# Where TensorE waits for the first weight chunks of a layer, and when GpSimd starts a chunk's split

### What is the reference?

```python
for i in range(DEPTH):                                    # 4 layers
    h = _ln(x, ln1_g[i], ln1_b[i])
    qkv = h @ w_qkv[i]                                    # 256 x 3072
    q, k, v = jnp.split(qkv, 3, axis=-1)
    x = _mha(_heads(q), _heads(k), _heads(v)) @ w_sa_o[i] + b_sa_o[i] + x
    ...                                                   # cross-attention, then feed-forward
```

### What does the change do?

The waits of TensorE for the first three low chunks of a layer (and, in layer 0, for one chunk loaded at the start) move from the heads of slots 1, 2, 3 and 5 to the product that reads the chunk: the q and k product of slots 1 and 5, the output product of pair 0 in slot 2, and the value product of slot 3. In batches 1 to 7 of a layer the first of the four pieces of a chunk (high of its first half) moves from between the two normalisations of slot 0 to the end of slot 0. The other three pieces stay.

```diff
-A_PIECES = {0: (0,), 1: (1,), 3: (2,), 4: (3,)}
+A_PIECES = {1: (1,), 3: (2,), 4: (3,)}
+A_PIECES_END = {0: (0,)}
...
             elif new:
+                if mode == "first" and s == 1 and a.l == 0:
+                    pe.wait_ge(w_lo, 3)
+                if mode == "first" and s == 5:
+                    pe.wait_ge(w_lo, a.l * PER_LAYER + NA_HIGH + 3)
                 a_qk_pe(pe, (s + 1) % NPAIR, a.uses + s + 1, a.lns + (2 if s == 7 else 1))
...
-                if p == 4 and mode == "first":
-                    pe.wait_ge(w_lo, a.l * PER_LAYER + NA_HIGH + 4)
+                if p in (0, 4) and mode == "first":
+                    pe.wait_ge(w_lo, a.l * PER_LAYER + NA_HIGH + (4 if p else 1))
...
             if new and s in A_V and not (s == 7 and mode == "last"):
+                if mode == "first" and s == 3:
+                    pe.wait_ge(w_lo, a.l * PER_LAYER + NA_HIGH + 2)
                 a_v_pe(pe, A_V[s], a.vuses + A_VNTH[s], a.lns + (2 if s == 7 else 1))
...
             if mode == "first":
                 for i in LOW_LO_END[l > 0].get(s, ()):
                     low_lo(pool, l, i)
-                for i in A_PIECES_FIRST_END.get(s, ()):
+            if new:
+                for i in (A_PIECES_FIRST_END if mode == "first" else A_PIECES_END).get(s, ()):
                     split_piece(pool, W1, b * CH, l * PER_LAYER + b + NA_HIGH + NA_LOW, i)
...
-                need = {2: 1, 3: 2, 5: 3}
-
                 def a_slot(a, s, mode, b):
-                    if mode == "first" and s == 1 and l == 0:
-                        pe.wait_ge(w_lo, 3)
-                    if mode == "first" and s in need:
-                        pe.wait_ge(w_lo, l * PER_LAYER + NA_HIGH + need[s])
                     a_slot_pe(pe, a, s, mode, None, At(pe, l - 1, B, 2) if l and s == 0 and mode == "first" else None)
```

### What did one profiled run look like?

The page is one execution under the profiler, slowest core; times in us unless marked ns, Lnnn a source line. Parts: engine busy times, 40 slices in busy tenths (PEclk is TensorE's granted clock), DMA queues, the critical chain, the costliest instruction groups (busy, mean ns, idle before and its releaser), DMA issues.

```text
span 3221.9 us, 80365 instructions
## 1 busy us (share of the span) xinstructions
PE 3077.0 (96%) x25640; PEld 2904.5 (90%) x25640; DVE 2570.2 (80%) x6090; ACT 2385.6 (74%) x7928; POOL 2203.9 (68%) x2686
## 2 busy tenths in 40 slices
PE   7999999999999999999999999999999999999898
PEld 6888899998898899999888889999888899999776
DVE  5778888877788788877788878887788888887677
ACT  5777788855777788864778778873788778883555
POOL 6767767777777767777776766777777766777211
PEclk9999999999999999999999999999999999999999
DMA  2000001101000001101100001100100001110200
GB/s 98 14 13 13 7 22 37 32 24 39 21 13 7 13 17 36 32 24 32 34 7 13 7 18 30 39 22 28 39 14 9 11 14 29 32 34 27 80 14 14
DMA packets 94534, 81.15 MB, mean 25 GB/s; under 512 B 76864, under 2 KB 80960, under 8 KB 94272
## 3 DMA queue, kind: packets, MB, share of 16 engines
q1 hardware_dynamic: 92400, 76.23, 8.5%
q10 hardware_dynamic: 1872, 1.62, 0.2%
HBM read 55.26 MB, written 2.10 MB: 18 GB/s over the span
## 4 chain that ended last, share of the span: by engine, by line
PE 70%; ACT 9%; issue 7%; DVE 7%; POOL 4%; DMA 1%; ACTq 0%; POOLq 0%; SPq 0%; DVEq 0%
PE sc L555 7%; PE pj L264 6%; PE pt L538 5%; PE pj L265 4%; PE pj L266 4%; PE pv L264 4%; PE pv L266 3%; PE pv L265 3%; PE po L264 3%; PE pt L937 3%; PE po L265 3%; PE po L266 3%; PE pv L528 3%; PE sc L264 3%; PE sc L266 3%
## 5 line engine op out<-in xcount | busy, mean ns | idle before, releaser
L787 POOL TENSOR_TENSOR prob<-prob,rsum 128x512 f32<-128x512 f32 x512 | 535.5, 1046 | 381.7 <-DVE rsum L695 381.6
L629 ACT ACTIVATE prob<-sc,nmax 128x256 f32<-128x256 f32 x1024 | 477.3, 476 | 220.9 <-DVE nmax L690 220.7
L699 DVE TENSOR_TENSOR ptl<-pt,pth 128x512 fp32r<-128x512 f32 x512 | 352.9, 689 | 139.4 <-ACT pth L615 131.2
L776 POOL TENSOR_TENSOR otl<-otr,oth 128x256 fp32r<-128x256 f32 x512 | 378.2, 739 | 40.2
L690 DVE TENSOR_REDUCE nmax<-sc 128x2 f32<-128x512 f32 x512 | 351.1, 686 | 65.4 <-PE sc L555 57.5
L771 POOL TENSOR_TENSOR oth<-otr,ones 128x256 fp32r<-128x256 f32 x512 | 342.1, 668 | 53.1 <-DVE otr L709 51.1
L615 ACT ACTIVATE pth<-pt 128x512 fp32r<-128x512 f32 x512 | 306.5, 599 | 94.8 <-PE pt L538 86.9
L1021 ACT ACTIVATE prob<-sc,nmax 128x77 f32<-128x77 f32 x1024 | 318.5, 324 | 17.6 <-DVE nmax L1072 10.2
L538 PE MATMUL pt<-ident,prob 128*128 128x128 f32 x2048 | 311.6, 275 | 16.0 <-POOL prob L787 10.2
L528 PE MATMUL pv<-pth,vhl 128*128 128x256 f32 x1024 | 301.9, 317 | 20.2 <-DVE otr L709 13.3
L264 PE MATMUL pj<-hTh,w0h 128*128 128x256 f32 x1024 | 316.2, 309 | 3.7 <-DVE hTl L371 3.7
(11 more groups left out here) (283 smaller groups left out, 12270.3 us busy)
## 6 DMA issues: line engine op xcount, KB each, us to landing
staged<-in_wts SPq DMA_DIRECT2D x83, 512.0 KB, 3.6
kbk<-w0h SPq DMA_DIRECT2D x192, 39.0 KB, 2.0
kbk<-w0l SPq DMA_DIRECT2D x192, 39.0 KB, 2.0
landed<-in_wts SPq DMA_DIRECT2D x11, 512.0 KB, 6.1
kbk<-w1h SPq DMA_DIRECT2D x64, 39.0 KB, 2.0
kbk<-w1l SPq DMA_DIRECT2D x64, 39.0 KB, 2.0
out_y<-otr SPq DMA_DIRECT2D x8, 256.0 KB, 2.1
xres<-in_x SPq DMA_DIRECT2D x1, 1536.0 KB, 9.5
```

The lines of the kernel that those rows point to most:

```text
L629: last = act.activation(prob[:, j, q * S:(q + 1) * S], sc[j][:, q * S:(q + 1) * S], ACT.Exp, bias=nmax[:, j, q:q + 1], accum_out=psums[:, ...
L699: dve.tensor_tensor(ptl[:, j, :], pt[j][:, :], f(pth[:, j, :]), ALU.subtract).then_inc(a_pl, 1)
L776: pool.tensor_tensor(otl[:, m, :], otr[:, m, :], f(oth[:, m, :]), ALU.subtract)\
L787: pool.tensor_tensor(v, v, rsum[:, j, 0:2].unsqueeze(2).to_broadcast([P, 2, S]), ALU.mult).then_inc(a_nm, 1)
```

### How long did it take before?

| | |
|---|---|
| median of 3 runs | 3225.92 us (3225.5 to 3227.45) |
| profiled execution, its time | 3223.76 us |
| profiled execution, its span | 3221.9 us |
| TensorE busy | 3077.0 us (96%) |
| VectorE / ScalarE / GpSimd busy | 80% / 74% / 68% |
| granted TensorE clock, mean | 0.995 |
| share of the chain that ended last: PE / ACT / DVE / POOL | 70% / 9% / 7% / 4% |
| GpSimd's wait for the load of `staged` before a piece's high half (L406) | 12.1 us, 4 times |

### What was expected?

TensorE was taken to bound stage A, except where a few waits stop it. Slot 3's 6 us, slot 5's 1.5 us and batch 1's 13 us made about 20 us less: 3206 us predicted, range 3193 to 3219 us.

### Did it help?

Run time went down by 0.62%.

The median went from 3225.71 us (3222.09 to 3227.45, 4 runs) to 3205.91 us (3204.77 to 3206.88, 4 runs): 19.80 us less, ratio 0.9938 with a 95% interval of 0.9926 to 0.9950. The profiled executions took 3223.76 and 3206.59 us, 17.17 us apart.

The account below looks back on a forecast made before the run.

Parts of the forecast that it names:

- Batch 1, predicted 13 us: Batch 1 of each layer: the moved piece meets landed data, gaining 4 x (2.0 + 1.3) = 13 us.
- The clock term of batch 1, 4 x 1.3 us: Batch 1 of four layers: low clock behind TensorE's stop saved, 1.3 us each, a little less than 1.7 us.
- the terms 4 x 2.0 and 4 x 1.3 us: Batch 1 of four layers: 2.0 us of TensorE standing and 1.3 us of low clock saved in each.
- First batch, predicted 6 us in slot 3 and 1.5 us in slot 5: Layer 0's first batch: nearly all of slot 3's 4.69 us wait plus some clock goes; slot 5's 4.05 us is partly filled.
- The over-sized term: Layer 0's first batch, slot 3: part of 3 us of low clock gained besides the wait, within the 6 us.
- Slot 5, predicted 1 us of the stop and 1.5 us in all: Layer 0's first batch: the reading product follows right behind the scores, so only about 1 us of 4.05 us is filled.
- The other 24 batches, predicted nothing: Slot 0 there: the 1.04 us piece precedes a normalisation waiting another 0.82 us; at the slot's end it meets similar slack.
- The way to slower that the prediction feared: Slot 1's first normalisation, delayed 1.04 us in 28 batches: +29 against -20 us, or 3235 us; slower by over 0.2%, 0.03.

### Why was the prediction right?

The main cause of the outcome is batch 1, the second of a layer's eight batches: there GpSimd no longer stands waiting for a load in front of a normalisation that TensorE needs. With the piece of the split moved in batch 1 alone, the kernel took 3213.89 us against 3225.75 us, 11.9 of the 19.8 us; the waits moved alone brought 5.7 us.

- **Batch 1, predicted 13 us, measured 12.8 us with the piece moved alone.** The prediction took a stop of TensorE of 2.0 us and 1.3 us of low clock behind it out of each of the four layers. GpSimd had stood up to 3.37 us in front of its piece in slot 0, for a chunk that was not in `staged` yet, because the load starts only when the last piece of the chunk before is done. In the first batch that last piece stands at the end of slot 7, right before batch 1; in the batches after it stands in slot 4, and no wait for the load is seen in their slot 0. Behind it in GpSimd's order stood the second normalisation, whose result TensorE's transposes wait for. At the slot's end the same wait is 0.3 to 0.6 us, and TensorE's stops of 1.64 to 2.22 us behind it are gone. The prediction had the data landed by then, which is not quite so; the size of what is left made no difference.

- **The clock term of batch 1, 4 x 1.3 us, had the wrong shape.** The prediction took it that TensorE's stop in batch 1 of each layer lowered the clock. In the profiled execution of the kernel before this holds for layers 0 and 1 only, as its windows behind the stops in layers 1, 2 and 3 show:

```profile
837.00:840.40 3.40, 3.40 (x17) 3.40 (x17) 2.06 (x6) 2.04 (x8) 3.00 (x3) 0.50 0.02 7
1578.00:1581.40 3.40, 2.07 (x16) 1.87 (x16) 1.82 (x7) 1.57 (x5) 3.32 (x6) 1.00 0.00 0
2322.00:2325.40 3.40, 2.85 (x22) 2.65 (x23) 1.72 (x4) 2.37 (x8) 3.32 (x5) 1.00 0.00 0
```

  The stops were 2.22, 1.73, 1.64 and 1.89 us, and the gains of the change at them 3.83, 3.59, 2.02 and 2.27 us. So removing a stop gained 0.4 us beyond it where the clock had stayed up, and 1.6 to 1.9 us where it had been halved. Another execution, of the kernel with only the waits moved, had stops of 1.54 and 2.01 us and the half clock in layers 2 and 3 too, and lost 1.43 and 1.51 us there to the kernel before. One such drop behind a stop of 1.5 to 2.2 us thus costs 1.2 to 1.5 us, and comes in some executions and not in others. The Trainium skill ("TensorE: Matmul & The Clock Gate", section "Terms") puts the price of low clock at its time x (1 - K/N), with K/N one half, which would be 1.7 us for the 3.4 us stretches shown above; the 1.43 and 1.51 us measured are a little less. In the last stage the trace after the change agrees less: 6.8 us at half clock, 3.4 us by that rule, put TensorE back by 2.9 us and left 1.4 us, since a wait of 1.39 us that the kernel before had behind them took up the rest. The stops alone are 7.5 us of the 11.7 us; the other 4.2 us are the two drops and about 0.4 us at each of the four. That the terms 4 x 2.0 and 4 x 1.3 us still sum to the measured size is partly luck.

- **First batch, predicted 6 us in slot 3 and 1.5 us in slot 5, measured 5.7 us with the waits moved alone.** The prediction said that the work in front of the reading product fills the wait. The stop of slot 3 went so: transposes, scores, q and k ran in the time of the former 4.69 us wait, and 0.31 us was left at the values. The stop of slot 5 shrank from 4.05 to 2.85 us. That is 5.6 us of standing less, and at the end of this batch TensorE is 5.5 us ahead of the kernel before. The over-sized term is the clock: the prediction counted part of 3 us of low clock as gained on top. Behind the removed stop that gain is there: TensorE's lead over the kernel before grows from 5.35 us at 38.9 us to 8.08 us at 45 us, by 2.7 us. By 86 us it was given back. Half clock stood at later places, 6.8 us from 50.5 us and 3.4 us from 67.5 us, behind which the lead was smaller by 1.35 and 1.5 us; around the two stops there were 10.2 us of it before and after. (A stretch of 3.4 us at 21 us, which only the kernel before had in this pair, is not the change's doing: it stood in the kernel with only the waits moved as well.) Small waits that came up behind the earlier start took the rest, as TensorE's timeline after the change shows, 1.0 us in place of 0.3 us:

```profile
44.88 0.39 PE L529 MATMUL pv<-pth,vhl 128*128 128x256 f32 x1 [0.17 <-DVE ptl L706]
...
46.67 0.66 PE L539 MATMUL pt<-ident,prob 128*128 128x128 f32 x4 [0.33 <-POOL prob L794]
...
47.60 0.36 PE L529 MATMUL pv<-pth,vhl 128*128 128x256 f32 x1 [0.28 <-DVE otr L716]
...
48.55 0.39 PE L556 MATMUL sc<-qkh 64*128 64x256 f32 x2 [0.24 <-ACT prob L636]
```

- **Slot 5, predicted 1 us of the stop and 1.5 us in all.** The stop shortened from 4.05 to 2.85 us. With the wait of slot 5 moved besides that of slot 3, TensorE was 2.2 us further ahead at the end of the first batch in single executions, but the medians, 3220.05 and 3219.13 us, do not show it. One single execution is not sure here: with the piece moved alone, which leaves this batch as it was, the same place came 2.3 us later than in the kernel before, with 3.4 us more of half clock ahead of it. The size of this term stays open within that noise.

- **The other 24 batches, predicted nothing.** Moved in batch 1 alone or in all seven, the piece gave 3213.89 and 3212.93 us with overlapping ranges (5 runs each), and in the two traces the gain in batch 1 is equal, so they bring at most about 1 us. The way to slower that the prediction feared, the moved piece delaying slot 1's first normalisation by 1.04 us, up to 29 us in 28 batches, is not seen: after the change the transposes wait for a normalisation 6 times, 3.1 us in all, of which 2 waits with 2.2 us lie in layer 0's first batch.

The total, 20 us predicted and 19.8 us measured, is closer than its terms: the parts measured alone add up to 18.5 us, the first batch was taken 1.8 us too high, and the rest of the agreement lies within the spread of the runs.

### What carries over to other kernels?

On an engine that works in a fixed order, a wait holds everything behind it, so put it directly in front of the instruction that needs it, and put work that waits for a load behind work that another engine is waiting for. Look for the one iteration after a change of mode: here a piece was harmless in 24 batches and cost 12 us in the four where its load had only just started. Where one of several stops remains, do not count on the clock's part of the gain: in the three executions with the first of two stops gone, 3.4 or 6.8 us of half clock stood behind the other. That removing the first moves it there is not shown, since with both stops standing 3.4 or 6.8 us stood behind the second as well.

### What did the runs show of the hardware?

The same stop of TensorE, 1.5 to 2.0 us long in batch 1 of layers 2 and 3, was followed by half clock (0.50 to 0.51 granted) in one execution and by full clock in another. In the execution of the kernel with only the waits moved it happened in all four layers, in that of the kernel before in two. The first batch of layer 0, left alone by the move of the piece, had 13.7 us of half clock in one execution and 17.1 us in another. In the last stage, which no kernel here changes, the profiled execution after the change had a stretch of half clock that the one before had not:

```profile
3105.40:3112.20 6.80, 6.80 (x29) 6.80 (x29) 3.53 (x12) 0.86 (x2) 0.94 (x2) 0.50 0.01 2
```

It came with 1.4 us of TensorE's lead over the kernel before given back, as in the trace with slot 3's wait alone, where 6.8 us of half clock at 3124 us cost 1.4 us too. It is part of why the profiled pair is only 17.2 us apart where the medians are 19.8 us apart.

The spread of one kernel goes with the granted clock. Of the 21 runs of the kernel before, the five with a mean of 0.993 took 3225.6 to 3229.7 us and the five with 0.995 took 3222.0 to 3224.9 us. The ranges were 7.7 us for the kernel before (21 runs), 3.4 us with the piece moved in batch 1 alone and 1.6 us with it moved in all seven (5 runs each). That it is the clock behind the four stops which makes this spread is not shown.

The Trainium skill ("TensorE: Matmul & The Clock Gate", section "What's actually happening") says that the activity the gate looks at is sampled on a clock of its own which does not start with the kernel. The traces agree as far as they go: 1.64 us of standing in batch 1 of layer 2 left 1.00 in one execution, and 1.54 us in the same place gave 0.51 in another.
